# A graph-attention kernel: W is turned by DMAs, and tests of pairs are read straight out of PSUM with no products of a sum between their batches

### Which function is being tuned?

```python
def att(h, adj, pair, Wq, bq, Wk, bk):
    sub, obj = pair[:, 0], pair[:, 1]
    q = (h[sub] @ Wq.T + bq).reshape(-1, 8, 64)
    k = (h[obj] @ Wk.T + bk).reshape(-1, 8, 64)
    s = ((q * k).sum(-1) / 8).T
    scores = zeros((8, n, n)).at[:, sub, obj].set(s)
    scores = where(adj == 0, -inf, scores)
    scores = scores.at[:, diagonal].set(1e-7)
    return softmax(scores, axis=2).sum(0) / 8 @ h

h = relu(layernorm(x))
return x + att(h, adj, pair, Wq, bq, Wk, bk)
```

### Which lines change?

- W is no longer turned by TensorE. ScalarE and VectorE split `w_raw` as it was loaded into two fp16 halves (`high_w`, `low_w`, 2048 elements per partition each) in the space of the first seven tiles of the adjacency, and four DMAs with `transpose=True` on the sync queue, ahead of all stores of the output and of `ah`, turn them.
- VectorE picks from PSUM itself; the copies of `keep_test` are gone. The 20 products that stood between the batches of the test come after its last count.
- The classes are spread in two halves, the first ahead of the adjacency's fourth tile, the second behind its seventh.
- `ah` has six buffers instead of four. Constants and the first weights come behind the candidates. The last two tiles' products stand at other places among the slots and the attention, and the overflow is summed and its flag read earlier.

```diff
-    TURN_W = {6: (0, 4), 7: (4, 8)}
     COUNTS = {1: (1, 2), 2: (2, 4), 3: (4, 6), 4: (6, 8), 5: (8, T)}
-    SLOT_TILE = 8
+    SPREAD_TILE = 6
     LATE = 9
-    AHBUF = 4
-    assert SLOT_TILE + 3 == T and LATE + 2 == T
+    AHBUF = 6
...
+        w16 = a16[:].rearrange("p t n -> p (t n)")[:, 0:4 * CC * H].rearrange("p (n s k) -> p n s k", n=2, s=2)
+        W16_TILES = (4 * CC * H + N - 1) // N
...
-            sp.wait_ge(class_kept, 1)
-            sp.dma_start(pair_dram[0:2 * TESTED * P, :].rearrange("(e i) o -> e (i o)", i=P),
-                         class_rows[:]).then_inc(class_stored, 16)
+            def spread(n):
+
+                a, b = n * TESTED, (n + 1) * TESTED
+                sp.dma_start(onehot[:, a:b, :].rearrange("p e i -> p (e i)"),
+                             pair_dram[a * P:b * P, :].rearrange("(o n) i -> o (n i)", o=1).broadcast_to(
+                                 [P, TESTED * P])).then_inc(class_spread[n], 16)
+
+            sp.wait_ge(class_stored, 16)
+            spread(0)
             for t in range(ABUF, T):
                 load_a(t)
-            sp.wait_ge(class_stored, 16)
-            sp.dma_start(onehot.rearrange("p e i -> p (e i)"),
-                         pair_dram[0:2 * TESTED * P, :].rearrange("(o n) i -> o (n i)", o=1).broadcast_to(
-                             [P, 2 * TESTED * P])).then_inc(class_spread, 16)
+                if t == SPREAD_TILE:
+                    spread(1)
             for n, b in enumerate((bq, bk)):
...
+            sp.wait_ge(bits_done, 1)
+            for s, ready in enumerate((w_high, w_low)):
+                for n in range(2):
+                    sp.wait_ge(ready, n + 1)
+                    sp.dma_start(w_parts[:, n, s, :, :, :].rearrange("p o c e -> p (o c) e"), w16[:, n, s, :],
+                                 transpose=True).then_inc(w_turned[n], 16)
...
-            def keep_w(k):
-
-                act.wait_ge(w_turned, k + 1)
-                nc.scalar.activation(w_parts[:, k // CC, k % CC, 0, :], p_w[k % 2][:], ACT.Copy,
+            def high_w(n):
+
+                nc.scalar.activation(w16[:, n, 0, :], w_raw[:, n, :, :].rearrange("p o c -> p (o c)"), ACT.Copy,
                                      scale=W_SPLIT).then_inc(w_high, 1)
...
-            def keep_test(b):
-                act.wait_ge(test_done, b + 1)
-                if b >= 4:
-                    act.wait_ge(test_picked, b - 3)
-                nc.scalar.activation(tested[:, b % 4, :], p_w[b % 2][:], ACT.Copy).then_inc(test_kept, 1)
-
             act.wait_ge(class_turned, 1)
             nc.scalar.activation(class_rows[:], p_class, ACT.Copy).then_inc(class_kept, 1)
+            act.wait_ge(class_kept, 1)
+            act.dma_start(pair_dram[0:2 * TESTED * P, :].rearrange("(e i) o -> e (i o)", i=P),
+                          class_rows[:]).then_inc(class_stored, 16)
...
-            for t in range(1, SLOT_TILE):
+            for t in range(1, TEST_TILE + 1):
                 keep_a(t)
-                if t == TEST_TILE:
+                if t == TEST_TILE - 1:
                     act.wait_ge(a_masked, T)
                     for n, w in enumerate((Wq, Wk)):
                         act.dma_start(w_raw[:, n, :, :], w.rearrange("(o p) c -> p o c", p=P)).then_inc(w_in, 16)
-                if t == TEST_TILE + 1:
-                    for b in range(BATCHES):
-                        keep_test(b)
-                    keep_ah(t - 2)
-                for u in range(*COUNTS.get(t, (0, 0))):
+                for u in range(*COUNTS[t]):
                     count_a(u)
-                if t != TEST_TILE:
-                    keep_ah(t - 1)
-                if t in TURN_W:
-                    for k in range(*TURN_W[t]):
-                        keep_w(k)
-            keep_a(SLOT_TILE)
-            keep_ah(SLOT_TILE - 1)
-            keep_a(SLOT_TILE + 1)
+                keep_ah(t - 1)
+            keep_a(TEST_TILE + 1)
+            act.wait_ge(w_in, 32)
+            act.wait_ge(any_ready, T - 1)
             act.wait_ge(a_counted, T)
-            for m in range(CC):
-                square_w(m)
+            act.wait_ge(a_turned, W16_TILES)
+            high_w(0)
+            high_w(1)
+            keep_ah(TEST_TILE)
+            square_w(0)
+            square_w(1)
+            keep_a(TEST_TILE + 2)
+            keep_ah(TEST_TILE + 1)
+            square_w(2)
+            square_w(3)
+            keep_a(TEST_TILE + 3)
+            keep_ah(TEST_TILE + 2)
+            keep_a(TEST_TILE + 4)
             nc.scalar.activation(warm[:], zero_w[:], ACT.Exp)
-            keep_ah(SLOT_TILE)
-            keep_a(SLOT_TILE + 2)
+            keep_ah(TEST_TILE + 3)
+            keep_a(TEST_TILE + 5)
...
-                    pe.wait_ge(test_kept, b - 1)
+                    pe.wait_ge(test_picked, b - 1)
...
-                    pe.wait_ge(onehots_ready, 2)
-                    pe.wait_ge(consts, 1)
+                    pe.wait_ge(onehots_ready, 1)
                     for b in range(BATCHES):
                         test(b)
-                        n = min(2 * b + 2, 2 * T)
-                        sum_neighbours(t, n, min(n + 2, 2 * T))
                         if b >= 2:
                             bits(b - 2)
                     bits(BATCHES - 2)
                     bits(BATCHES - 1)
-                elif t in TURN_W:
-                    pe.wait_ge(consts, 1)
-                    k = TURN_W[t][0]
-                    turn_w(k)
-                    turn_w(k + 1)
-                    sum_neighbours(t, 0, 8)
-                    turn_w(k + 2)
-                    sum_neighbours(t, 8, 16)
-                    turn_w(k + 3)
-                    sum_neighbours(t, 16, 2 * T)
+                    sum_neighbours(t, 2, 2 * T)
...
-            t = SLOT_TILE
+            t = T - 2
             pe.wait_ge(a_t_kept, t + 1)
             turn_a(t + 1)
             pe.wait_ge(ah_kept, t - 1)
-            sum_neighbours(t, 0, 12)
             pe.wait_ge(bias_in, 32)
-            pe.wait_ge(bits_done, 1)
+            pe.wait_ge(consts, 1)
             pe.wait_ge(cand_ready, 1)
             start_with_bias(p_q, 0, 0, CC)
             start_with_bias(p_k[0], 1, 0, CC // 2)
-            pe.wait_ge(w_kept, 2 * CC)
+            sum_neighbours(t, 0, 8)
             pe.wait_ge(counts_ready, 1)
             nc.tensor.matmul(p_base, before16[0:EP, :], hit_part[:], start=True, stop=True).then_inc(base_done, 1)
-            sum_neighbours(t, 12, 2 * T)
+            sum_neighbours(t, 8, 14)
             pe.wait_ge(tops_ready, 1)
             pe.wait_ge(onehot_ready, 1)
             add_slots()
-            t = SLOT_TILE + 1
+            sum_neighbours(t, 14, 2 * T)
+
+            t = T - 1
             pe.wait_ge(a_t_kept, t + 1)
-            turn_a(t + 1)
             pe.wait_ge(ah_kept, t - 1)
-            sum_neighbours(t, 0, 6)
+            sum_neighbours(t, 0, 4)
+            pe.wait_ge(codes_compared, 1)
             pe.wait_ge(over_ready, 1)
             nc.tensor.matmul(p_over, ones16[0:EP, :], hit_count[:, 0:2], start=True,
                              stop=True).then_inc(over_done, 1)
-            sum_neighbours(t, 6, 12)
+            sum_neighbours(t, 4, 8)
             pe.wait_ge(over_taken, 1)
-            pe.wait_ge(codes_compared, 1)
             pe.wait_ge(got_sub, 16)
             turn_parts(0, parts_sub)
-            sum_neighbours(t, 12, 16)
+            sum_neighbours(t, 8, 10)
+            pe.wait_ge(w_turned[0], 32)
             project(p_q, 0, 0, CC, 0)
             pe.wait_ge(got_obj, 16)
             turn_parts(1, parts_obj)
-            sum_neighbours(t, 16, 2 * T)
             project(p_q, 0, 0, CC, 1).then_inc(q_done, 1)
-
-            t = SLOT_TILE + 2
-            pe.wait_ge(a_t_kept, t + 1)
             start_with_others()
+            pe.wait_ge(w_turned[1], 32)
             for n in range(2):
                 if n:
                     pe.wait_ge(q_kept, 1)
...
                 for m in range(2):
                     last = project(p_k[n], 1, n * CC // 2, (n + 1) * CC // 2, m)
                 last.then_inc(k_done, 1)
-            pe.wait_ge(ah_kept, t - 1)
-            sum_neighbours(t, 0, 6)
+            sum_neighbours(t, 10, 13)
...
-            sum_neighbours(t, 6, 14)
+            sum_neighbours(t, 13, 2 * T)
...
-                dve.wait_ge(test_kept, b + 1)
+                dve.wait_ge(test_done, b + 1)
                 picked = onehot[:, TESTED + b * BATCH:TESTED + (b + 1) * BATCH, :].rearrange("p e i -> p (e i)")
-                V.tensor_tensor(picked, tested[:, b % 4, :], picked, ALU.mult).then_inc(test_picked, 1)
+                V.tensor_tensor(picked, p_w[b % 2][:], picked, ALU.mult).then_inc(test_picked, 1)
...
-            def low_w(k):
-
-                dve.wait_ge(w_high, k + 1)
-                V.scalar_tensor_tensor(out=w_parts[:, k // CC, k % CC, 1, :], in0=p_w[k % 2][:], scalar=W_SPLIT,
```

(110 more changed lines are left out.)

### What did one profiled run look like?

How to read it: one execution, slowest core, us unless ns; L and a number is a source line. 1 busy time by engine, 2 the same in 40 slices (tenths; PEclk the granted TensorE clock), 3 DMA queues, 4 the chain that set the end, 5 groups by cost and what they waited for, 6 DMA issues and landing times.

```text
span 136.0 us, 1945 instructions
## 1 busy us (share of the span) xinstructions
PE 94.3 (69%) x638; PEld 52.3 (38%) x638; DVE 93.3 (69%) x279; ACT 71.6 (53%) x128; POOL 63.4 (47%) x62
## 2 busy tenths in 40 slices
PE   0000357659989999599409978879696799999500
PEld 0000323014445454355306445543262478765100
DVE  2788999999729779756692559489628961257970
ACT  4067899980499999887213254289822331002000
POOL 4677778788788888400057777500017202000300
PEclk9999999977999999999975799999779999999975
DMA  2999984898799999960008001708404362000014
GB/s 42 356 374 308 363 218 113 287 319 294 252 303 379 367 402 396 396 217 0 0 0 309 1 0 44 270 1 311 155 0 131 107 231 77 5 0 2 5 49 124
DMA packets 12253, 24.50 MB, mean 180 GB/s; under 512 B 4086, under 2 KB 4222, under 8 KB 12111
## 3 DMA queue, kind: packets, MB, share of 16 engines
q1 hardware_dynamic: 9183, 21.01, 44.3%
q10 hardware_dynamic: 1056, 2.10, 4.1%
q0 software_dynamic: 2000, 1.22, 3.7%
HBM read 16.25 MB, written 8.19 MB: 180 GB/s over the span
## 4 chain that ended last, share of the span: by engine, by line
DVE 33%; PE 31%; DMA 19%; ACT 7%; issue 6%; SPq 1%; DVEq 1%; ACTq 0%
PE p_ah L985 15%; DMA w_space<-pair_dram 10%; DMA a_space<-in_adj_dram 5%; ACT ht L842 4%; DMA xt<-in_x_dram 4%; PE p_s L1052 4%; DVE o_t L1393 3%; DVE a L1344 3%; PE p_w L962 3%; DVE w_space L1247 2%; DVE o_t L1397 2%; PE p_w L1007 2%; DVE stats L1305 2%; DVE h_parts L1337 2%; PE p_w L1164 1%
## 5 line engine op out<-in xcount | busy, mean ns | idle before, releaser
L985 PE MATMUL p_ah<-h_parts,a_t 128*128 128x512 f16 (+3 forms) x242 | 64.6, 411 | 5.3 <-ACT a_t L858 4.5
L772 POOL DMA_INDIRECT adj_at<-in_adj_dram,pair_at_i x35 | 41.9, 1197 | 12.0 <-issue 10.4
L985 PEld LDWEIGHTS p_ah<-h_parts,a_t 128*128 128x128 f16 (+3 forms) x242 | 24.2, 105 | 33.0 <-issue 6.7
L772 POOL DMA_INDIRECT adj_cand<-in_adj_dram,cand_at_i x14 | 14.0, 1001 | 17.1 <-DVE cand_at_i L1282 13.2
L972 PE MATMUL p_tr<-ident,a 128*128 128x128 f16 (+3 forms) x121 | 8.9, 225 | 11.5 <-DVE a L1344 9.2
L867 ACT ACTIVATE hs_t<-a 128x1354 f16<-128x1354 f16 (+1 forms) x11 | 14.6, 1330 | 0.5
L876 ACT ACTIVATE ah<-p_ah 128x512 f32<-128x512 f32 x9 | 5.3, 591 | 17.7 <-PE p_ah L985 8.2
L856 ACT ACTIVATE a_t<-p_tr 128x1280 f16<-128x1280 f16 (+1 forms) x11 | 13.1, 1188 | 1.9 <-PE p_tr L972 1.9
L972 PEld LDWEIGHTS p_tr<-ident,a 128*128 128x128 f16 (+3 forms) x121 | 7.8, 103 | 14.5 <-DVE a L1344 9.6
L1344 DVE TENSOR_SCALAR a<-a_space 128x1354 f16<-128x1354 f32 (+1 forms) x11 | 9.6, 880 | 3.5 <-DMA a_space<-in_adj_dram 3.3
L1349 DVE SCALAR_TENSOR_TENSOR w_space<-p_w,w_space 128x512 f16<-128x512 f32 x8 | 5.3, 688 | 8.1 <-ACT w_space L816 8.1
(11 more groups left out here) (207 smaller groups left out, 134.0 us busy)
## 6 DMA issues: line engine op xcount, KB each, us to landing
a_space<-in_adj_dram SPq DMA_DIRECT2D x10, 677.0 KB, 6.6
w_space<-pair_dram SPq DMA_DIRECT2D x1, 2816.0 KB, 13.2
out_dram<-o_t SPq DMA_DIRECT2D x10, 256.0 KB, 2.4
ah_dram<-ah SPq DMA_DIRECT2D x9, 256.0 KB, 2.8
xt<-in_x_dram SPq DMA_DIRECT2D x2, 1024.0 KB, 6.9
h_dram<-h_parts SPq DMA_DIRECT2D x2, 1024.0 KB
a_space<-in_L_gnn_Wq_dram ACTq DMA_DIRECT2D x1, 1024.0 KB, 8.7
a_space<-in_L_gnn_Wk_dram ACTq DMA_DIRECT2D x1, 1024.0 KB, 11.0
```

Source lines behind the costliest of these rows:

```text
L772: return pool.indirect_dma_start(dst, None, flat(adj), bass.IndirectOffsetOnAxis(ap=at, axis=0))
L985: last = nc.tensor.matmul(p_ah[t % 2][0:r, :], a_t[0:rows(j), t % TBUF, j, 0:r], half[0:rows(j), j, :], start=(n == 0), stop=(n == 2 * T - 1))
```

### What were the times without the change?

| What | Value |
|---|---|
| Time, median of three | 137.95 us |
| Profiled execution, its own time | 137.86 us |
| Span of that execution | 136.0 us |
| TensorE busy (matmuls) | 94.3 us, 69% |
| VectorE busy | 93.3 us, 69% |
| ScalarE busy | 71.6 us, 53% |
| GpSimd busy | 63.4 us, 47% |
| Mean granted TensorE clock | 0.932 of full |
| Chain that ended last | VectorE 33%, TensorE 31%, DMA 19%, ScalarE 7% |

### What was predicted before the run?

Up to 54 us TensorE's first-tile products bound the kernel, then one chain of tests, candidates, gathers, slots and attention. Savings of 8.4 us for the slots, about 2 after them and 1 from the flag make 11: 126.8 us, range 121.5 to 134.

### Did it help?

Change in run time: -7.2%.

The changed kernel takes 128.09 us (median of four, 127.6 to 129.62) against 137.81 us for the kernel before on the same chip: a ratio of 0.928, 95% interval 0.922 to 0.934, or 9.7 us less. A second measurement, on another chip, gave 128.91 us (127.98 to 130.97) against 137.22: a ratio of 0.949, 0.932 to 0.966. The times are medians of all executions, the ratios go by the fast ones alone, since a kernel's executions fall into a fast and a slow state.

What follows compares the result with a forecast made beforehand.

Steps and rivals of the forecast that it cites:

- its first term: Up to the slots: they come near 92 instead of 100.4 us, 8.4 us of the gain.
- the other two: Behind the slots: about 2 us less after them, and 1 us from the flag read earlier.
- Tests at 55.8 us, eleven picks in 7.6 us: Tests start near 55.8 instead of 57.4 us; eleven picks from PSUM take about 7.6 us, where tests and picks took 9.1.
- The 20 products behind the tests cost nothing: The displaced products, 4.3 us, fall where TensorE waits some 4 us for an `ah` buffer, a wait six buffers remove.
- The price in clock: After the sparse tests TensorE runs at a lower clock, which costs some 2 us, as in tile 6.
- The gathers end near 88 us, the slots come near 92: Candidates come 2.2 us earlier, their gathers end near 88 us, and the slots near 92 instead of 100.4 us.
- About 2 us behind the slots, and 1 from the flag: After the slots about 2 us go, with 18 products (3.9 us) moved ahead; the flag read earlier gives 1 us.
- The transposing DMAs as the danger: Four transposes precede all stores in one queue; at 7.5 us each, output buffers free some 16 us late: about 141 us.
- the rate of the spread: The 13.25 us DMA spreading the pair classes; by its rate, transposing 2 MB of W was set at 9.6 us.
- the foretold slack of 25 us: For W's transposing DMAs, 25 us were said to be to spare.

### Why was the prediction right, and where a step of it failed?

The forecast was 126.8 us in a range of 121.5 to 134, about 11 us less: 8.4 us by the slots' products, 2 behind them, 1 from the overflow's flag. Measured were 128.09 us. The mechanism was in the sum, but its first term was too large (5.2 us measured) and the other two too small (4.6 instead of 3). That the total came within 1.3 us is in part luck, since these errors have opposite signs. By stage, from the profile of before and the second one of the changed kernel (span 126.2 us):

| Reached at | Before | Changed | Less |
|---|---|---|---|
| Candidates ready | 69.0 us | 66.7 us | 2.3 us |
| Hits looked up | 95.8 | 93.2 | 2.6 |
| Slots' products | 100.2 | 95.0 | 5.2 |
| Rows of the slots turned | 106.6 | 99.8 | 6.8 |
| Sum for the softmax | 122.6 | 113.7 | 8.9 |
| End | 136.0 | 126.2 | 9.8 |

**The main cause.** The chain of tests, candidates, gathers, slots and attention begins earlier and has less of the tiles' products in it: the slots' products come 5.2 us earlier, and 4.6 us less lie behind them. It takes three parts of the change together, and each was taken back by itself: with the test in its old form (copied by ScalarE, two products behind each batch) the kernel took 130.94 us; with W turned on TensorE again 130.73; with the last three tiles' products in their old places 131.31; the changed kernel took 128.09 and 128.91. So each is worth some 2 to 3 us. They hang together: without W's turning TensorE has time to spare (it waits 2.5 to 3.3 us for the hits, and with W turned on it not at all), 18 products of the last tiles fill such time while the gathers run, and with the tests out of PSUM the candidates are ready 2.1 to 2.5 us earlier than with the old test. What the spread in two halves, the later constants, the six buffers and the earlier flag give by themselves was not tried.

**Tests at 55.8 us, eleven picks in 7.6 us.** Right: they began at 55.85 us (56.35 in the second profile) and the picks took 7.2 us from the first to the last; a pick out of PSUM cost 686 ns, where the estimate used 0.69 us from another pass over PSUM.

**The 20 products behind the tests cost nothing.** Right in the result; the reason held in part. The forecast put the products into a wait for a buffer of `ah` that six buffers remove. TensorE did run through that stretch, but a wait of 1.4 us for such a buffer is left at tile 8, and the products cost nothing because TensorE waits later anyhow. With them put back between the batches the kernel took 128.76 us, within the scatter of the changed one: what TensorE saves there it waits at tile 8, 7.0 us, where ScalarE needs a buffer of `ah` whose store stands behind the transposing DMAs. The price in clock was as foretold, some 2 us: the granted clock was 0.73 during the tests, which leave TensorE gaps, and 0.54 in the 2.7 us behind them; the 20 products took 5.79 us (6.36 in the second profile), where 20 at full clock take 4.3.

**The gathers end near 88 us, the slots come near 92.** This step failed: the hits came at 93.2 to 93.5 us and the slots at 95.0 to 96.6. 88 us is what comes out if the 14 gathers keep the 18 us of the trace before (69.27 to 87.25 us) and the last lands some 3 us later; what VectorE does beside them was not asked. With W turned by DMAs, its low halves are made out of `w_raw` and `w16`, both in SBUF, in two passes of 2.28 us right after the candidates; before, they were made out of PSUM in passes of 0.69 us. The first two gathers meet these passes and take 2.90 and 1.87 us, where 0.94 is what an undisturbed one takes; before they met shorter passes of the plain rows and took 1.35 and 1.12. The last gather starts 20.4 us after the first instead of 17.0: 2.3 us of that are the first two, and 1.1 five later ones that start within the plain rows' passes of 0.75 us and take 1.14 to 1.37 us. That the long passes hold the first two was shown by changing them alone: cut into eight of 512 elements, these gathers took 1.30 and 1.47 us and the kernel 125.26 us beside 128.91 on one chip. (Of the 3.75 us by which the hits then come earlier in the profiled execution, 1.2 lie ahead of the gathers.) With the transposing DMAs left out the two took 2.89 and 1.87 us as before, so these are not the cause. The Trainium skill, "SBUF — State Buffer", section "Who interferes with whom", states that a VectorE instruction with two SBUF inputs contends with a GpSimd instruction that reads SBUF, and that such contention is an exclusive lock. The trace agrees: the gathers that such a pass lengthened ended 0.81 to 0.85 us after it. What in a gather reads SBUF is not shown by any run here.

**The rest of the miss** is the landing of the last gather, 5.9 to 6.6 us after its issue, where the 14 gathers of the kernel before had a median of 3.1 and at most 5.5. With the transposing DMAs left out it was 5.26 us and the kernel took 128.69 us, so they explain little. The stores of the output and of `ah`, which now come in a row between 75 and 89 us, may be the cause, but this was not tried.

**About 2 us behind the slots, and 1 from the flag.** Too small, which covered part of the miss: from the slots to the end the kernel took 35.8 us before and 31.2 after, 4.6 us less. The overflow is settled earlier, so from slots to turning the rows it is 4.8 instead of 6.4 us; from turned rows to softmax sum 14 products stand instead of 24, and it is 13.9 instead of 16.0 us; the other 8 of the 18 products stood behind that sum, and the tail is 0.9 us shorter.

**The transposing DMAs as the danger.** The way to the other side was that each takes 7.5 us and the kernel 141 us (a time for which the forecast gives no working). They were no danger, but took longer than the estimate. It set 9.6 us for 2 MB by the rate of the spread; they landed 4.6 to 5.9 us after their issue, and the four issues kept the sync queue from 63.8 to 74.8 us, with the first store of `ah` behind them. The Trainium skill, "Advanced Engine Details and Errata", section "X-Bar Transpose (TRN2)", calls such transposes as fast as regular DMAs. The trace differs: with the DMA engines full (share 1.06) they moved 189 GB/s between 66.5 and 74.9 us, where the stores of `h` and the loads of W in the kernel before moved 400 at a share of 1.05 (48.4 to 57.4 us). The measurement decides. The projections needed W at 102 us, and the last of the four had landed by 78, so the foretold slack of 25 us held nearly in full.

### What carries over to other kernels?

When work moves from PSUM to SBUF or from many passes to few, look at what runs beside it on GpSimd: here two long VectorE passes held the gathers on which the chain had come to depend, and cutting them into eight cost VectorE 0.45 us and took 2.0 us off the first two gathers.
Take back each part of a bundled change by itself: three parts here were worth some 2 to 3 us each, while another that the title names, no products between the batches, was worth nothing, because TensorE's freed time ended in another wait.
When a change puts new work beside a stretch, take the stretch's price from a row in which such work runs beside it, not from the stretch as it was.

### What did the runs show of the hardware that was not expected?

- A gather on GpSimd that starts within a VectorE pass over two SBUF tensors ended 0.81 to 0.85 us after that pass: it took 2.90 and 1.87 us beside passes of 2.28 us, 1.30 and 1.47 beside passes of 0.69 us, 1.14 to 1.37 beside plain rows' passes of 0.75 us, and 0.94 beside passes of 0.69 us with one input in PSUM (W turned on TensorE). One that started 0.04 us into a plain rows' pass took 0.94 us all the same (85.70 us in the first profile of the changed kernel); why is open.
- Four transposing DMAs of 512 KB from SBUF to SBUF each took 1.9 to 3.1 us to issue and landed 4.6 to 5.9 us after the issue began; the DMA engines counted as full (share 1.06) at 189 GB/s.
- TensorE's clock during the tests differs from execution to execution of the same order: in the first profile of the changed kernel the granted clock was 1.00 up to 59.4 us and 0.51 from there to 63.8 us (from 2.4 to 1.2 GHz, a test from 0.39 to 0.61 us); with short passes it was 0.95 over all the tests (0.39 us to the last).
